# A two-colour layer: its head loaded by halves over two queues, and its last mix on VectorE alone

**Profile.** The page is one execution under the profiler, slowest core; times in us unless marked ns, Lnnn a source line. Parts: engine busy times, 40 slices in busy tenths (PEclk is TensorE's granted clock), DMA queues, the critical chain, the costliest instruction groups (busy, mean ns, idle before and its releaser), DMA issues.

```text
span 162.3 us, 2092 instructions
## 1 busy us (share of the span) xinstructions
PE 158.6 (98%) x785; PEld 125.8 (77%) x785; DVE 141.7 (87%) x161; ACT 122.7 (76%) x80; POOL 1.7 (1%) x9
## 2 busy tenths in 40 slices
PE   8999999999999999999999999999999999999993
PEld 2678588888888886888888888888888888788871
DVE  0567697999994999999999999999999999976882
ACT  3238599899999997999999999998595994402110
POOL 4000000000000000000000000000000000000000
PEclk9999999999999999999999999999999999999999
DMA  4999999999999996999999995979198700000000
GB/s 160 382 413 409 422 418 411 425 416 420 418 420 418 402 425 238 432 422 422 420 420 424 422 386 228 315 313 406 24 388 317 309 4 0 2 0 4 0 4 1
DMA packets 8811, 48.12 MB, mean 297 GB/s; under 512 B 1112, under 2 KB 1376, under 8 KB 4320
## 3 DMA queue, kind: packets, MB, share of 16 engines
q1 hardware_dynamic: 8648, 47.95, 73.4%
q10 hardware_dynamic: 152, 0.02, 0.1%
HBM read 47.97 MB, written 0.00 MB: 296 GB/s over the span
## 4 chain that ended last, share of the span: by engine, by line
PE 93%; DMA 3%; DVE 1%; SPq 1%; ACT 0%; issue 0%
PE bank L711 88%; DMA raw<-head 3%; PE bank L385 2%; PE bank L725 1%; PE bank L394 1%; PE bank L369 0%; DVE w_lo L583 0%; ACT w_hi L510 0%; DVE x_cast L606 0%; SPq L429 0%; SPq L432 0%; PE bank L376 0%; SPq L434 0%; SPq L435 0%; PE bank L401 0%
## 5 line engine op out<-in xcount | busy, mean ns | idle before, releaser
L711 PE MATMUL bank<-x_cast,w_hi 128*128 128x512 f32 x320 | 101.4, 393 | 0.3 <-DVE x_cast L606 0.2
L711 PE MATMUL bank<-x_cast,w_lo 128*128 128x512 f32 x320 | 100.4, 390 | 0.0
L576 DVE SCALAR_TENSOR_TENSOR psq_acc<-raw,con,psq_acc 128x1024 f32<-128x1024 f32 x64 | 78.0, 1279 | 0.2 <-DMA raw<-x 0.2
L499 ACT ACTIVATE low_bits<-raw 128x4096 uint8<-128x4096 uint16 x20 | 72.3, 3615 | 0.4
L711 PEld LDWEIGHTS bank<-x_cast,w_hi 128*128 128x128 f32 x320 | 59.7, 188 | 15.2 <-issue 2.0
L711 PEld LDWEIGHTS bank<-x_cast,w_lo 128*128 128x128 f32 x320 | 60.4, 189 | 12.7
L506 ACT CAST x_cast<-raw 128x2048 fp32r<-128x2048 f32 x19 | 36.1, 1908 | 9.9 <-PE bank L711 7.3
L564 DVE CAST x_cast<-raw 128x2048 fp32r<-128x2048 f32 x16 | 19.6, 1222 | 1.0 <-DMA raw<-x 1.0
L556 DVE TENSOR_TENSOR w_lo<-raw,w_hi 128x1024 fp32r<-128x1024 f32 x8 | 9.8, 1222 | 4.0 <-ACT w_hi L490 4.0
L292 ACT ACTIVATE black<-bank,con 128x256 f32<-128x256 f32 (+1 forms) x6 | 3.3, 544 | 12.6 <-PE bank L711 12.6
L606 DVE CAST x_cast<-raw 128x1024 fp32r<-128x1024 f32 (+1 forms) x12 | 7.1, 602 | 6.4 <-DMA raw<-head 6.4
(11 more groups left out here) (51 smaller groups left out, 29.5 us busy)
## 6 DMA issues: line engine op xcount, KB each, us to landing
raw<-x SPq DMA_DIRECT2D x35, 1024.0 KB, 8.1
raw<-head SPq DMA_DIRECT2D x9, 512.0 KB, 8.3
raw<-w SPq DMA_DIRECT2D x8, 512.0 KB, 9.0
raw<-head SPq DMA_DIRECT2D x4, 256.0 KB, 5.9
side<-stm SPq DMA_DIRECT2D x1, 512.0 KB, 8.0
raw<-head SPq DMA_DIRECT2D x1, 384.0 KB, 3.2
con<-consts SPq DMA_DIRECT2D x1, 229.0 KB, 7.7
raw<-head SPq DMA_DIRECT2D x1, 128.0 KB, 3.3
```

The costliest lines, as they stand in the source:

```text
L499: nc.scalar.activation(low_bits[:, :, :], words.rearrange("p k (n h) -> p k n h", h=2)[:, :, :, 0], ACT.Copy, accum_out=low_sums[:, pair:p ...
L576: done = nc.vector.scalar_tensor_tensor(acc, x_raw[:, s % RING, kk], weight, acc, ALU.mult, ALU.add)
L711: return nc.tensor.matmul(bank[:, acc_bank(s // PER, m, b), :], (w_hi, w_lo)[part][:, tile_place(k), m * P:(m + 1) * P], x_cast[:, s % CAS ...
```

**Old kernel.**

| | before |
|---|---|
| time, median of 3 runs | 164.79 us (164.24 to 165.16) |
| the profiled execution's own time | 164.08 us |
| its span | 162.3 us |
| TensorE products (PE) | 158.6 us busy, 98% of the span |
| VectorE (DVE) | 141.7 us busy, 87% |
| ScalarE (ACT) | 122.7 us busy, 76% |
| moved by DMA | 48.12 MB, mean 297 GB/s over the span |

**Reference program.**

```python
wp = wfts @ ft_w.T + ft_b
bp = bfts @ ft_w.T + ft_b
w, wpsqt = wp[:, :256], wp[:, 256:]
b, bpsqt = bp[:, :256], bp[:, 256:]
acc = stm * concat([w, b], 1) + (1.0 - stm) * concat([b, w], 1)
x = clip(acc, 0, 1)
x = clip(x @ l1_w.T + l1_b, 0, 1)
x = clip(x @ l2_w.T + l2_b, 0, 1)
x = x @ l3_w.T + l3_b
return x + (wpsqt + bpsqt) * (stm - 0.5)
```

**Change tried.** The first tile's second block and the second tile's weights are loaded on ScalarE's queue, ahead of the column's weights `wp`. The second tile is loaded in two halves on SyncE's queue. The third tile too is cast by blocks, and the low parts of three groups of weights are made behind a cast instead of ahead of it. The products of the tiles up to the eighth now go by weight part, block and half, and wait for the blocks one by one. In the end, ScalarE's `black` is gone: VectorE makes two side arrays first and then forms both halves of the mix from the accumulator, 512 columns at a time. The biases of the small layers are added by quarters, and the last products of the first small layer are ordered and awaited in another way. Some small arrays share one buffer.

```diff
-BY_BLOCKS = 2
+LOAD_BLOCKS = 2
+BY_BLOCKS = 3
-... ("w1", HALF), ("x1", WIDE), ("w2", KS * HALF), ("x2", WIDE),
+... ("w1", HALF), ("x1", COLS), ("block1", COLS), ("w2", KS * HALF), ("x2", WIDE),
...
+        def dve_sides(dve):
+            for at in (0, BATCH):
+                nc.vector.tensor_scalar(side[:, at:at + UNIT], side[:, UNIT:BATCH], -1.0, 1.0,
+                                        ALU.mult, ALU.add).then_inc(sides_ready, 1)
+
+        def dve_mix_both(dve, m, b, turn):
+            n0, n1 = b * BLOCK, (b + 1) * BLOCK
+            accumulator = bank[:, acc_bank(1, m, b), :]
+            white = accumulator[:, 0:BLOCK].unsqueeze(1).broadcast_to([P, 2, BLOCK])
+            black_part = accumulator[:, BLOCK:COLS].unsqueeze(1).broadcast_to([P, 2, BLOCK])
+            bias = con[:, C_FTB + m:C_FTB + m + 1]
+            step = 3 * turn
+            sides = side.rearrange("p (i n) -> p i n", n=UNIT)
+            both = diff.rearrange("p (i n) -> p i n", i=2)
+            other = black[:, 0].rearrange("p (i n) -> p i n", i=2)
+            nc.vector.scalar_tensor_tensor(both, white, bias, sides[:, 1:3, n0:n1], ALU.add, ALU.mult).then_inc(mix_step[1], 1)
+            nc.vector.scalar_tensor_tensor(other, black_part, bias, sides[:, 0:2, n0:n1], ALU.add, ALU.mult).then_inc(mix_step[1], 1)
+            halves = hidden0[:, :, n0:n1].rearrange("p (i m) n -> p i m n", m=MT)[:, :, m, :]
+            dve.wait_ge(mix_step[1], step + 2)
+            nc.vector.tensor_tensor(halves, both, other, ALU.add).then_inc(mix_step[1], 1)
+            dve.wait_ge(mix_step[1], step + 3)
+            nc.vector.tensor_scalar(halves, halves, 0.0, 1.0, ALU.max, ALU.min).then_inc(hidden0_ready[1], 1)
...
         def pe_biases(pe):
-            nc.tensor.matmul(L1_BANK, con[0:1, C_B1:C_B1 + P], ones[0:1, :], ...)
-            nc.tensor.matmul(L2_BANK, con[0:1, C_B2:C_B2 + P], ones[0:1, :], ...)
+            for layer_bank, at in ((L1_BANK, C_B1), (L2_BANK, C_B2)):
+                for q in range(QUARTERS):
+                    nc.tensor.matmul(layer_bank[quarter(q), :], con[0:1, at + q * HID:at + (q + 1) * HID], ones[0:1, :], ...)
...
             sp.dma_start(raw[:, W_END - HALF:W_END + COLS], head_part(head, "slab")).then_inc(slab_landed, 16)
-            sp.dma_start(x_raw[:, 0, 0, COLS:WIDE], head_part(head, "block")).then_inc(x_block_landed, 16)
-            load_first_weights(1)
             load_first(1)
+            sp.dma_start(x_raw[:, 0, 1, COLS:WIDE], head_part(head, "block1")).then_inc(x_block_landed[1], 16)
             load_first_weights(2)
...
+            act.dma_start(x_raw[:, 0, 0, COLS:WIDE], head_part(head, "block")).then_inc(x_block_landed[0], 16)
+            act.dma_start(first_raw(1), head_part(head, "w1")).then_inc(w_first_landed[0], 16)
             act.dma_start(con[:, C_WP:C_ALL], wp).then_inc(wp_landed, 16)
...
-            act.wait_ge(hidden0_ready[0], MT)
-            for b in range(BLKS):
-                for m in range(MT):
-                    act.wait_ge(end_set_done, MT * b + m + 1)
-                    act_black(act, 1, m, b, b + 1, 1)
...
-                    if b == 0:
+                    if b == 0 and t < KS:
                         first_lo_part(t).then_inc(lo_first_ready, 1)
             first_lo_part(2).then_inc(lo_ready, 1)
             for t in range(BY_BLOCKS, FIRST * KS):
-                if t == 2 * KS:
-                    first_lo_part(3).then_inc(lo_first_ready, 1)
-                if t == 3 * KS:
-                    first_lo_part(4).then_inc(lo_ready, 1)
...
                 cast_first(t, slice(0, WIDE))
                 if t == 2 * KS:
+                    first_lo_part(3).then_inc(lo_first_ready, 1)
                     set_up_psq()
+                if t == 3 * KS:
+                    first_lo_part(4).then_inc(lo_ready, 1)
...
             dve_psq_sum(dve, 1, 1)
+            dve_sides(dve)
+            dve.wait_ge(sides_ready, 2)
             for b in range(BLKS):
                 for m in range(MT):
                     dve.wait_ge(end_set_done, MT * b + m + 1)
-                    dve_mix(dve, 1, m, b, b + 1, 1, MT * b + m)
+                    dve_mix_both(dve, m, b, MT * b + m)
...
-            for t in range(BY_BLOCKS, CH_SLOTS * KS):
-                pe.wait_ge(cast_first_ready, FIRST_CASTS[t])
-                pe.wait_ge(hi_first_ready, 3)
+            for t in range(KS, FIRST_CHUNKS * CH_SLOTS * KS):
...
+                pe.wait_ge(hi_first_ready, t // KS + 2)
                 for part in range(2):
-                    if part == 1:
-                        pe.wait_ge(lo_ready, 1)
-                    for m in range(MT):
-                        for b in range(BLKS):
+                    if part == 1 and t // KS % CH_SLOTS == 1:
+                        pe.wait_ge(lo_ready, t // KC + 1)
+                    elif part == 1:
+                        pe.wait_ge(lo_first_ready, 3)
+                    for b in range(BLKS):
+                        if part == 0 and (b == 0 or t < BY_BLOCKS):
+                            pe.wait_ge(cast_first_ready, FIRST_CASTS[t] - (b == 0 and t < BY_BLOCKS))
+                        for m in range(MT):
                             last = main_product(t // KS, t % KS, m, part, b)
...
-            for m in range(MT):
-                pe.wait_ge(hidden0_ready[1], m + 1)
-                pe_l1(pe, m, 0, 1, False)
+            pe.wait_ge(hidden0_ready[1], MT + 1)
+            pe_l1(pe, 0, 0, BLKS, False)
             pe_psq(pe, 1)
-            for m in range(MT):
-                pe.wait_ge(hidden0_ready[1], MT + m + 1)
-                last = pe_l1(pe, m, 1, BLKS, False)
-            last.then_inc(l1_done[1], 1)
+            pe_l1(pe, 1, 0, 1, False)
+            pe.wait_ge(hidden0_ready[1], 2 * MT)
+            pe_l1(pe, 1, 1, BLKS, False).then_inc(l1_done[1], 1)
```

More of the change, by code:

```diff
@@ L59 @@
                slice(2 * KC - KS, 2 * KC), slice(KC, 2 * KC - KS))
-HEAD_ROWS = ([("slab", HALF + COLS), ("block", COLS), ("w1", HALF), ("x1", WIDE), ("w2", KS * HALF), ("x2", WIDE),
+HEAD_ROWS = ([("slab", HALF + COLS), ("block", COLS), ("w1", HALF), ("x1", COLS), ("block1", COLS), ("w2", KS * HALF), ("x2", WIDE),
               ("x3", WIDE), ("w3", KS * HALF), ("x4", WIDE), ("w4", KS * HALF)]
@@ L151, in build @@
         x_cast = sb("x_cast", [P, CASTS, KS, WIDE], F32R)
-        low_bits = sb("low_bits", [P, 2 * KS, WIDE], U8)
+        shared = sb("shared", [P, KS * WIDE // 2], F32)
         low_sums = sb("low_sums", [P, SLOTS // 2], F32)
@@ L162, in build @@
         pick = sb("pick", [P, HID + 2 * QUARTERS - 1], F32)
-        side = sb("side", [P, BATCH], F32)
+        side = sb("side", [P, BATCH + UNIT], F32)
         diff = sb("diff", [P, UNIT], F32)
@@ L168, in build @@
         psq = sb("psq", [P, UNIT], F32)
[L169 to L172, removed]
         bank = ctx.enter_context(nc.psum_tensor("bank", [P, 8, COLS], F32))
         W_END = W_RING * KC * HALF
+        low_bits = shared[:, :].bitcast(U8).rearrange("p (k n) -> p k n", n=WIDE)
+        hidden1, hidden2, y = (shared[:, i * P:(i + 1) * P] for i in range(3))
+        y_last = shared[0:QUARTERS, 3 * P:4 * P]
         w_raw = raw[:, 0:W_END].rearrange("p (j k n) -> p j k n", k=KC, n=HALF)
@@ L209, in build @@
         slab_landed = sem("slab_landed")
-        x_block_landed = sem("x_block_landed")
+        x_block_landed = [sem(f"x_block_landed{t}") for t in range(LOAD_BLOCKS)]
         x_first_landed = [sem(f"x_first_landed{i}") for i in range(1, FIRST * KS)]
@@ L237, in build @@
         hidden_step = [sem(f"hidden_step{r}") for r in range(RUNS)]
+        sides_ready = sem("sides_ready")
         mix_step = [sem(f"mix_step{r}") for r in range(RUNS)]
@@ L257, in wait_block @@
         def wait_block(eng, t, b):
-            if t == 0:
-                eng.wait_ge((slab_landed, x_block_landed)[b], 16)
+            if t < LOAD_BLOCKS and b == 1:
+                eng.wait_ge(x_block_landed[t], 16)
+            elif t == 0:
+                eng.wait_ge(slab_landed, 16)
             else:
@@ L263, in wait_tile @@
         def wait_tile(eng, t):
-            for b in range(BLKS if t == 0 else 1):
+            for b in range(BLKS if t < LOAD_BLOCKS else 1):
                 wait_block(eng, t, b)
@@ L375, in pe_biases @@
         def pe_biases(pe):
[L376 to L379, removed]
+            for layer_bank, at in ((L1_BANK, C_B1), (L2_BANK, C_B2)):
+                for q in range(QUARTERS):
+                    nc.tensor.matmul(layer_bank[quarter(q), :], con[0:1, at + q * HID:at + (q + 1) * HID], ones[0:1, :],
+                                     start=True, stop=False, skip_group_check=True)
         def pe_l1(pe, m, b0, b1, begins):
@@ L428, in load_first @@
             def load_first(t):
-                sp.dma_start(x_raw[:, t // KS, t % KS], head_part(head, f"x{t}")).then_inc(x_first_landed[t - 1], 16)
+                cols = slice(0, COLS if t < LOAD_BLOCKS else WIDE)
```

(33 more changed lines are left out.)

**After the run.** The kernel needs nearly the same time, 0.38% less.

The changed kernel takes 164.07 us (163.81 to 164.84, 13 runs) beside 164.88 us of the kernel before (164.21 to 165.64, 13 runs): a ratio of 0.9962, 95% interval 0.9945 to 0.998. By this ratio the change is about 0.63 us faster (0.33 to 0.91); the two medians lie 0.81 us apart. The profiled execution took 163.81 us with a span of 162.0 us (before 164.08 and 162.3).

What follows compares the result with a forecast made beforehand. The prediction took TensorE to bound the kernel from first to last product, except in the head, early slots and tail. It summed 164.79 - 0.5 (head) - 0.1 (tail) = 164.2 us, range 163.4 to 165.0.

Steps and rivals of the forecast that it cites:

- A second queue brings work earlier, and half of the 0.9 us lost before 3 us comes back: Head: transfer engines move only 119 and 197 GB/s before 3 us; of a loss near 0.9 us about half returns.
- The slot cast at 27.74 us lets only 0.2 us of the head's gain survive without an earlier stream: Early slots: this cast waited 0.63 us for its transfer and ends only 0.2 us before TensorE wants it.
- Both waits of TensorE, 0.24 and 0.50 us, mostly go: Head: waits for the second tile's cast, 0.24 us, and the third tile's, 0.50 us, should mostly go.
- the 0.5 us forecast for the head: Head: total gain expected from shorter waits and an earlier stream, 0.5 us.
- The block delays the slab, the first product comes 0.6 us later: Head, slower case: block and weights on ScalarE's queue share transfer engines with the slab; first product some 0.6 us later.
- the case for a slower kernel: Head and tail: first product some 0.6 us later, mixes 2.8 us each, 165.2 us; chance of slower 0.08.
- mixes of 2.8 us: Tail, slower case: mixes reading 512 columns from PSUM take 2.8 us each, so the tail is late too.
- The end brings 0.1 us: Tail: new mix and clip total 2.62 us, but side arrays come first and biases become eight products; 0.1 us gained.
- An earlier TensorE gains little in the end, because VectorE's mixes then follow each other: Tail: four mixes from 147.36 end at 157.84 if without a wait, so a much earlier TensorE gains little.

**Why the prediction came out as it did.**

The main cause of the measured gain, 0.63 us by the ratio, is twofold: the second queue in the head, without which the head gains nothing and with which it gains about 0.4 us, and the new end, which makes about 0.23 us.

The end's part is read from the traces: the stretch from the first product behind the last accumulator to the last output's issue fell from 5.64 us to 5.40 to 5.42 in all traces but one. The new end alone took 0.9974 of the time before (0.9954 to 0.9994). The head's part is what is left, 0.63 - 0.23 = 0.4 us, or 0.6 us by the medians. That the queue makes it is shown best with 11 warm-up products instead of 9, which bring the executions close together: there the changed kernel took 0.995 of the time before (0.993 to 0.997), and the same with the two transfers back on one queue 1.0004 (0.9976 to 1.0032), so the queue decides 0.9 us. With the 9 warm-up products of the change the runs point the same way, but less clearly: it took 0.9994 (0.9968 to 1.002) with the two transfers back on one queue, the kernel before took 0.9979 (0.9953 to 1.0006) with these two alone on the second queue, and the new head with the old end 0.9983 (0.9962 to 1.0003). None of these three is told apart from no change. The rest of the new head brings nothing without the queue: with one queue the changed kernel took as long as the kernel before (1.0004 and 0.9994), although the end's 0.23 us are in it.

*The time and the direction.* 164.2 us was forecast, 164.07 measured. The sum was near, its terms less so, and as two steps below show, that is in part luck.

*A second queue brings work earlier, and half of the 0.9 us lost before 3 us comes back.* This step failed in its reason. The slices before 3 us are nearly unchanged: 119 and 197 GB/s before, 116 and 220 after, and other traces with one queue moved up to 357 GB/s in the second of them. What the queue changes is when the tiles are issued and land: SyncE issues a transfer every 0.47 us, and with two of them taken away it issued the third tile at 2.62 instead of 3.56 us in the pair with the longer warm-up, where it landed 1.07 us earlier. From 3.0 to 6.75 us the four traces with one queue moved 296 to 377 GB/s, the five with two 348 to 398. That the earlier issue is what makes the tile land earlier is an inference, and with one queue the second tile's two halves are themselves an issue more (the kernel before issued the third tile at 3.09); that the tile lands earlier with two queues and TensorE waits 0.90 us for its cast with one is in the rows. The Trainium skill, page "DMA: Bandwidth & Descriptors", section "Issuing engines are not separate DMA queues", says that transfers of all issuing engines run on the same 16 engines and interleave, and that a second issuer saves only issue time, usually little beside the transfer. The traces agree on the interleaving, as the slab's landing went from 3.2 to 3.9 us; in the pair with the longer warm-up the second issuer was worth 0.9 us.

*The slot cast at 27.74 us lets only 0.2 us of the head's gain survive without an earlier stream.* This step failed too. The stream was not earlier there: the change casts that slot at 27.75 us, still waiting 0.17 us for its transfer, and all nine traces cast it at 27.74 to 28.21. About 0.4 us of the head's gain survived even so. The limit did not bind. By the count of its products TensorE took the slot at 29.33 us in the trace of before, 0.36 us behind the cast's end at 28.97, and at 29.24 after the change, 0.26 us behind it. And the traced execution of before was a quick one: three other traces with one queue reached the column's products at 19.86 to 20.05 us instead of its 19.09, and its median execution, at about 19.9 us by an estimate from the times, had 0.8 us more room.

*Both waits of TensorE, 0.24 and 0.50 us, mostly go.* They went, but not into the time of the traced pair: the first product starts 0.75 us later, which puts TensorE's idle time ahead of the first tile instead of between tiles. A new wait of 0.20 us stands at 15.18, where the sixth tile's cast follows VectorE's set-up of the column's weights; a run with the set-up further down, at 0.9988 (0.9964 to 1.0013), does not settle what it costs. Between the two profiled executions only 0.09 us of the head's gain remain at the column's products. That the 0.5 us forecast for the head lies near the 0.4 us found is luck in part: it was worked out from a quick execution, in which little of it was to be had.

*The block delays the slab, the first product comes 0.6 us later.* This part of the case for a slower kernel came, as 0.75 us, but the runs show no price for it, since TensorE then waits for a later tile: with one queue the first product stood at 4.38 us and the kernel took 0.9994 of the time before, with the new end in it. The other part, mixes of 2.8 us, did not come.

*The end brings 0.1 us.* The mechanism held, the size was off: 0.23 us. Mixes that follow each other take 2.51 us from start to start, not 2.62, as an operation that needs no result of the one before it starts about 0.09 us ahead of that one's end (148.22 beside 148.31). The first of them began at 147.56 us instead of the 147.36 that was counted, since the column's sum ended at 146.85 instead of 146.50. And the biases by quarters did not cost more: TensorE goes from the first product behind the last accumulator to the first of the first small layer in 0.77 us (154.96 to 155.73) instead of 0.98 (155.01 to 155.99). Timeline, before and after:

```profile
155.99 1.07 PE L385 MATMUL bank<-hidden,con 128*32 128x128 f32 x16
...
155.73 0.65 PE L414 MATMUL bank<-hidden,con 128*32 128x128 f32 x16
```

This matters, because in the chain of before TensorE itself ended its other small products at 157.97, next to the clip's end at 157.95:

```profile
157.86 0.07 PE bank L369
157.93 0.04 PE bank L385 x2
157.97 0.04 issue
158.00 0.63 PE bank L385 x8
```

Shortening VectorE's part alone would have left TensorE's; that is read from these rows, and no run tried it.

*An earlier TensorE gains little in the end, because VectorE's mixes then follow each other.* So it is. In the chain that ended last, after the change, VectorE stands in a row:

```profile
154.74 0.43 DVE hidden L344
155.17 0.66 DVE diff L338
155.83 0.67 DVE black L339
156.50 0.02 issue
156.52 0.70 DVE hidden L342
157.23 0.02 issue
157.25 0.44 DVE hidden L344
157.69 0.04 issue
157.73 0.63 PE bank L414 x8
```

With the longer warm-up TensorE was where it had been, 154.95 instead of 154.96, but VectorE began its mixes at 147.97 instead of 147.56, and the last output was issued 0.40 us later (160.78).

**What to carry to other kernels.**

Where a head is fed by transfers in a row, look at which tile TensorE waits for last, and at when that transfer is issued: a second issuing queue can pay although the first product comes later. Where two engines end together, as here VectorE's last clip and TensorE's other small products, both have to get shorter before the end does. Before a change of half a microsecond is read from two traces, look at how far executions of one kernel lie apart, and find a point behind which they all run alike; here that was the column's first products.

**What the hardware showed that was not expected.**

TensorE's pace in the head differs between executions of one kernel. Until some point a product of 512 columns takes 0.43 us, the 1.2 GHz level, and behind it 0.23 us, the 2.4 GHz level, though the profile's granted clock reads 1.00 in all these stretches. With one queue products follow the warm-up with little or no idle time, and the pace rose at 4.8 to 6.2 us. With two queues and 9 warm-up products TensorE is idle for 0.5 to 0.8 us between the warm-up and the first product at 5.3 to 5.4 us; the pace rose ahead of it in one trace and at 9 to 10 us in three, which put the column's products at 20.06 to 20.50 us instead of 19.00. With 11 warm-up products, and no idle time, the trace shows the quick pace from the first product on, and the executions lay within 0.51 us instead of 1.03. With one queue the longer warm-up left a spread of 1.7 us; there TensorE's wait for a tile's transfer, 0.90 us in the trace, is the likely source. That the idle time delays the rise is borne out by these runs, not proved. The Trainium skill, page "TensorE: Matmul & The Clock Gate", section "What's actually happening", says that the number of products at the low level changes from run to run of the same kernel; the traces agree, with none and with about ten in executions of the same head.
